# Table-lookup network on one core: the last two body tables in two parts each, and a new place for the late sums

### Which function is being tuned?

```python
emb = jax.vmap(lambda tab, idx: tab[idx])(tables, cat_features)
emb_btd = jnp.transpose(emb, (1, 0, 2))
wide_num = jax.nn.relu(numerical @ w_wide + b_wide)
linear_output = jnp.sum(emb_btd, axis=1) + wide_num
x = jnp.concatenate([numerical, emb_btd.reshape(B, T * D)], axis=1)
x = jax.nn.relu(x @ W1 + b1)
x = jax.nn.relu(x @ W2 + b2)
return jax.nn.sigmoid(x @ W3 + b3 + linear_output)
```

### What was edited?

The body is now a list of parts: 22 whole tables and, for the last two, two halves of 256 samples each, with a semaphore of its own for each part's rows. A half is transposed, copied, summed and multiplied with half the columns. For the late tiles, the identity matmul that adds a tile's rows (`add_tile`) is taken out of `sum_tile`; it is issued after the next tile's transposes, before the second layer, or, for an even tile, after the odd tile's transposes and before the third layer.

```diff
+HALVED = 2
+    PARTS = [(t, 0, CH) for t in ORDER[:-HALVED]] + [(t, lo, lo + CH // 2) for t in ORDER[-HALVED:] for lo in range(0, CH, CH // 2)]
+    LAST = len(PARTS)
-        gathered = {t: sem(f"gathered{t}") for t in ORDER}
+        gathered = [sem(f"gathered{t}_{lo}") for t, lo, hi in PARTS]
...
-            def turn_table(step):
+            def turn_part(i):
+                t, lo, hi = PARTS[i]
+                pe.wait_ge(gathered[i], 16 * by_pool(i))
+                if i >= 2:
+                    pe.wait_ge(copied, i - 1)
+                for c in range(lo, hi):
...
+                    mm = nc.tensor.transpose(turn[i % 2][:, chunk(c)], emb[:, t, c, :], ident[:, :])
                 mm.then_inc(turned, 1)
...
+            def sum_part(i):
+                t, lo, hi = PARTS[i]
+                cols = slice(lo * P, hi * P)
+                for j in range(2):
+                    nc.tensor.matmul(total[j][:, lo // 2 * P:hi // 2 * P], ident[:, :], emb[:, t, lo + j:hi:2, :],
+                                     start=(i == 0), stop=False, skip_group_check=True)
                 wait_w1(t)
-                pe.wait_ge(copied, step + 1)
+                pe.wait_ge(copied, i + 1)
                 for k in range(KH):
+                    mm = nc.tensor.matmul(first_layer[k][:, cols], w1[:, t, chunk(k)], emb_t[:, i % SLOTS, cols],
                                           start=False, stop=False, skip_group_check=True)
                 mm.then_inc(used, 1)
-            for step in range(BODY):
-                turn_table(step)
-                sum_table(step)
+            for i in range(LAST):
+                turn_part(i)
+                sum_part(i)
...
+            def add_tile(n):
+                c, g = divmod(n, LATE)
                 if c >= 2 and g == 0:
                     pe.wait_ge(y_ready, c - 1)
                 nc.tensor.matmul(total_of(c), ident[:, :], emb[:, BODY + g, c, :],
...
             for c in range(CH):
                 n = c * LATE
                 turn_tile(n)
                 if c >= 1:
+                    add_tile(n - 1)
                     layer2(c - 1)
                 sum_tile(n)
                 turn_tile(n + 1)
+                add_tile(n)
                 if c >= 1:
                     layer3(c - 1)
                 sum_tile(n + 1)
+            add_tile(TILES - 1)
             layer2(CH - 1)
             layer3(CH - 1)
...
+            for i, (_, lo, hi) in enumerate(PARTS):
+                cols = slice(lo * P, hi * P)
+                act.wait_ge(turned, i + 1)
...
+                nc.scalar.copy(emb_t[:, i % SLOTS, cols], turn[i % 2][:, cols]).then_inc(copied, 1)
```

More of the change, by code:

```diff
@@ L37, in build, with part_of, by_pool @@
     assert len(ORDER) == BODY and all(t == 0 for t, c in BY_SYNC + BY_SCALAR)
+    PARTS = [(t, 0, CH) for t in ORDER[:-HALVED]] + [(t, lo, lo + CH // 2) for t in ORDER[-HALVED:] for lo in range(0, CH, CH // 2)]
+    LAST = len(PARTS)
     BODY_TILES = [(0, 0)] + [(t, c) for t in ORDER for c in range(CH) if (t, c) != (0, 0) and (t, c) not in BY_SYNC + BY_SCALAR]
-    def by_pool(t):
-        return sum((t, c) not in BY_SYNC + BY_SCALAR for c in range(CH))
+    def part_of(t, c):
+        return next(i for i, (u, lo, hi) in enumerate(PARTS) if u == t and lo <= c < hi)
+    def by_pool(i):
+        t, lo, hi = PARTS[i]
+        return sum((t, c) not in BY_SYNC + BY_SCALAR for c in range(lo, hi))
     rows = tables.rearrange("t v d -> (t v) d")
@@ L204, in _ @@
             gp.wait_ge(first_steps, 3)
-            gather(0, 0, first_row[:, :], gathered[0])
+            gather(0, 0, first_row[:, :], gathered[part_of(0, 0)])
             gp.wait_ge(rows_ready, 1)
             landed = 0
-            last_tile = {t: max(k for k, tile in enumerate(BODY_TILES) if tile[0] == t) for t in ORDER if t != 0}
-            ends = sorted((k, t) for t, k in last_tile.items())
+            last_tile = {part_of(t, c): k for k, (t, c) in enumerate(BODY_TILES) if t != 0}
+            ends = sorted((k, i) for i, k in last_tile.items())
             def pace(k, landed):
@@ L215, in pace @@
                     if landed == len(ends) or ends[landed][0] > k - AHEAD:
-                        t = ends[landed - 1][1]
-                        gp.wait_ge(gathered[t], 16 * by_pool(t))
+                        i = ends[landed - 1][1]
+                        gp.wait_ge(gathered[i], 16 * by_pool(i))
                 return landed
@@ L221, in _ @@
                 landed = pace(k, landed)
-                gather(t, c, column(t, c), gathered[t])
+                gather(t, c, column(t, c), gathered[part_of(t, c)])
             for n in range(TILES):
@@ L252, in _ @@
                                 ident[0:KH + 2, 0:KH + 2]).then_inc(vecs_turned, 1)
-            def turn_table(step):
[L255 to L259, removed]
+            def turn_part(i):
[4 more added lines that the diff above has]
+                for c in range(lo, hi):
                     if (t, c) in fetched:
                         pe.wait_ge(fetched[t, c], 16 * P)
-                    mm = nc.tensor.transpose(turn[step % 2][:, chunk(c)], emb[:, t, c, :], ident[:, :])
+                    mm = nc.tensor.transpose(turn[i % 2][:, chunk(c)], emb[:, t, c, :], ident[:, :])
                 mm.then_inc(turned, 1)
@@ L269, in wait_w1 @@
                     seen.add(part)
[L271 to L275, removed]
+            def sum_part(i):
+                t, lo, hi = PARTS[i]
+                cols = slice(lo * P, hi * P)
+                for j in range(2):
+                    nc.tensor.matmul(total[j][:, lo // 2 * P:hi // 2 * P], ident[:, :], emb[:, t, lo + j:hi:2, :],
+                                     start=(i == 0), stop=False, skip_group_check=True)
                 wait_w1(t)
-                pe.wait_ge(copied, step + 1)
+                pe.wait_ge(copied, i + 1)
                 for k in range(KH):
-                    mm = nc.tensor.matmul(first_layer[k][:, :], w1[:, t, chunk(k)], emb_t[:, step % SLOTS, :],
+                    mm = nc.tensor.matmul(first_layer[k][:, cols], w1[:, t, chunk(k)], emb_t[:, i % SLOTS, cols],
                                           start=False, stop=False, skip_group_check=True)
                 mm.then_inc(used, 1)
-            for step in range(BODY):
-                turn_table(step)
-                sum_table(step)
+            for i in range(LAST):
+                turn_part(i)
+                sum_part(i)
             def turn_tile(n):
@@ L290, in turn_tile @@
                 if n < 2:
-                    pe.wait_ge(copied, BODY - 1 + n)
+                    pe.wait_ge(copied, LAST - 1 + n)
                 else:
@@ L415, in _ @@
             regs = []
[L416 to L421, removed]
+            for i, (_, lo, hi) in enumerate(PARTS):
+                cols = slice(lo * P, hi * P)
+                act.wait_ge(turned, i + 1)
+                if i >= SLOTS:
+                    act.wait_ge(used, i - SLOTS + 1)
+                nc.scalar.copy(emb_t[:, i % SLOTS, cols], turn[i % 2][:, cols]).then_inc(copied, 1)
+                for t, c, b in places[i * ROWS_A_STEP:(i + 1) * ROWS_A_STEP]:
                     if b % REGS == 0:
```

### What does the profiler show before the change?

One profiled execution on the slowest core, in us unless ns is written; L12 is line 12 of the kernel. 1 busy time (PEld: TensorE's weight loads), 2 busy tenths in 40 slices (PEclk: granted clock), 3 DMA queues, 4 the chain that ended last, 5 costly groups with the idle time before them and its releaser, 6 DMA issues.

```text
span 141.9 us, 1840 instructions
## 1 busy us (share of the span) xinstructions
PE 102.1 (72%) x386; PEld 58.2 (41%) x386; DVE 5.9 (4%) x22; ACT 20.5 (14%) x42; POOL 96.4 (68%) x108
## 2 busy tenths in 40 slices
PE   0685299956759595586568559829958989588992
PEld 0215255522435143234224315425444545247880
DVE  2400200000000000000000000000000000001120
ACT  0400011101112011011101101101111111013441
POOL 2777377777777777777777777777777777777100
PEclk9999999999999999999999999987999999999999
DMA  3979933532244545662352441442522532223210
GB/s 90 324 250 299 212 58 60 55 62 58 46 52 62 60 45 60 61 49 61 57 56 62 44 65 46 52 64 56 54 64 41 44 67 58 55 44 55 53 36 19
DMA packets 9246, 10.84 MB, mean 76 GB/s; under 512 B 3018, under 2 KB 7619, under 8 KB 9235
## 3 DMA queue, kind: packets, MB, share of 16 engines
q0 software_dynamic: 3232, 6.63, 32.9%
q1 hardware_dynamic: 4624, 3.80, 8.8%
q10 hardware_dynamic: 1379, 0.29, 1.1%
HBM read 10.45 MB, written 0.26 MB: 75 GB/s over the span
## 4 chain that ended last, share of the span: by engine, by line
POOL 58%; issue 20%; PE 10%; DMA 9%; ACT 1%; DVE 1%; ACTq 0%
POOL emb L198 58%; DMA emb<-in_L_rec_tables,row_idx 7%; PE first_layer L303 3%; PE mlp L315 2%; DMA first_cat<-in_r_cat_features 1%; PE first_layer L279 1%; PE total L309 1%; ACT late_t L428 1%; PE turn L294 1%; PE total L274 1%; PE turn L262 0%; PE total L323 0%; ACT y L437 0%; DVE h L389 0%; DVE cat_lim L349 0%
## 5 line engine op out<-in xcount | busy, mean ns | idle before, releaser
L198 POOL DMA_INDIRECT emb<-in_L_rec_tables,row_idx x100 | 94.4, 944 | 32.4 <-issue 30.2
L279 PE MATMUL first_layer<-emb_t,w 128*128 128x512 f32 x96 | 48.8, 632 | 2.9 <-ACT emb_t L420 2.8
L262 PE MATMUL turn<-ident,emb 128*128 128x128 f32 x96 | 16.4, 296 | 25.7 <-DMA emb<-in_L_rec_tables,row_idx 25.4
L262 PEld LDWEIGHTS turn<-ident,emb 128*128 128x128 f32 x96 | 11.0, 148 | 44.2 <-DMA emb<-in_L_rec_tables,row_idx 42.1
L420 ACT COPY emb_t<-turn 128x512 f32<-128x512 f32 x24 | 14.1, 585 | 103.9 <-PE turn L262 94.6
L274 PE MATMUL total<-emb,ident 128*128 128x256 f32 x96 | 26.5, 401 | 0.0
L279 PEld LDWEIGHTS first_layer<-emb_t,w 128*128 128x128 f32 x96 | 17.3, 198 | 20.8 <-issue 12.7
L274 PEld LDWEIGHTS total<-emb,ident 128*128 128x128 f32 x96 | 17.4, 202 | 1.5
L384 DVE TENSOR_SCALAR h<-first_layer,vec_cols 128x128 f32<-128x128 f32 x4 | 1.4, 351 | 118.8 <-PE first_layer L303 118.8
L303 PE MATMUL first_layer<-late_t,w 128*128 128x128 f32 x32 | 5.4, 292 | 1.2 <-ACT late_t L428 0.8
L303 PEld LDWEIGHTS first_layer<-late_t,w 128*128 128x128 f32 x32 | 4.2, 190 | 2.6 <-ACT late_t L428 2.6
(11 more groups left out here) (35 smaller groups left out, 17.9 us busy)
## 6 DMA issues: line engine op xcount, KB each, us to landing
emb<-in_L_rec_tables SPq DMA_DIRECT2D x256, 0.5 KB
w<-in_L_rec_W SPq DMA_DIRECT2D x2, 1152.0 KB, 13.0
emb<-in_L_rec_tables ACTq DMA_DIRECT2D x128, 0.5 KB
emb<-in_L_rec_tables,row_idx POOLq DMA_INDIRECT x100, 3.5
w<-in_L_rec_W SPq DMA_DIRECT2D x1, 768.0 KB, 5.2
w<-in_L_rec_W SPq DMA_DIRECT2D x1, 256.0 KB, 3.0
out<-y SPq DMA_DIRECT2D x4, 64.0 KB, 1.6
w<-in_L_rec_W ACTq DMA_DIRECT2D x1, 128.0 KB
```

Of the source, the lines that this page charges most:

```text
L198: nc.gpsimd.indirect_dma_start(emb[:, t, c, :], None, rows, bass.IndirectOffsetOnAxis(ap=index, axis=0)).then_inc(landed, 16)
L262: mm = nc.tensor.transpose(turn[step % 2][:, chunk(c)], emb[:, t, c, :], ident[:, :])
L279: mm = nc.tensor.matmul(first_layer[k][:, :], w1[:, t, chunk(k)], emb_t[:, step % SLOTS, :], start=False, stop=False, skip_group_check=True)
```

### How fast was the old version?

| what | before |
| --- | --- |
| median time of 3 runs | 143.94 us |
| the profiled execution's own time | 143.71 us |
| its span | 141.9 us |
| TensorE matmul busy | 102.1 us (72%) |
| GpSimd busy | 96.4 us (68%) |
| ScalarE busy | 20.5 us (14%) |
| VectorE busy | 5.9 us (4%) |
| mean granted TensorE clock (share of full) | 0.988 |
| chain that ended last | GpSimd 58%, issue 20%, TensorE 10%, DMA 9% |

### What was expected?

Gathers set the pace up to about 123.3 us, then TensorE is the limit; 143.94 us less 0.9 for the halves and 0.9 for the moved adds gives 142.2 us, expected 141.7 to 143.0 us.

### Faster or slower?

The kernel now needs 1.1% less time.

The changed kernel takes 142.21 us (median of 4 runs, 141.93 to 142.95) against 143.99 us for the kernel before: ratio 0.9885, 95% interval 0.9843 to 0.9927. Measured again on another occasion it took 142.53 us against 143.62 us, ratio 0.9919 (0.9885 to 0.9952). It is faster, by 1.1 to 1.8 us by the two pairs of medians. Some executions of a kernel run slower than the rest; the ratios leave these out, the medians do not.

What follows compares the result with a forecast made beforehand.

Steps and rivals of the forecast that it cites:

- The adds: Late tiles: an odd tile's add moves into 0.32 us of copy wait, 0.22 us per pair, 0.9 us; the other gives nothing.
- The way to the other side: Halves of 2.2 us start late tiles no earlier than 127.3 us, sigmoid delays each pair: 144.6 us; chance of slower 0.03.
- The halves: Last two body tables: four halves of 1.76 us from 118.53 us end near 125.6 instead of 126.45 us, 0.9 us gained.
- Two halves: Per halved body table: 3.5 us where a whole took 3.15 us, because the copy is no longer fully hidden.
- The late rows: Tile 7 is multiplied near 135.2 us, after its rows land at 133.4 us, so GpSimd does not take the gain back.

### Why was the prediction right: the moved adds as sized, the halves less, and the late rows not on time?

**The main cause.** The change took the time from 143.99 to 142.21 us, and 143.62 to 142.53 us in a second comparison, mainly because the addition of each even late tile's rows now runs while TensorE waits for the next tile's copy. (The late tiles are the eight pieces of 128 rows of the last two tables, worked off one by one, two to a pair.) That took the pace from 2.80 to 2.57 us for each pair of late tiles. With the moved adds alone, the way from the first late transpose to the last sigmoid fell from 13.13 to 12.21 us, by 0.92 us, and the time to 0.991 of before. With the last two body tables in halves and the adds in their old place the time was 0.995 of before, and the late tiles started 0.57 us earlier. Both are clear of 1; which is larger is read from the traces, for the intervals of the two ratios overlap.

**The adds: right.** The forecast was 0.22 us for each of four pairs, 0.9 us; alone they gave 0.92 us in the trace. It was also said that only the adds placed into a copy wait pay, and those put ahead of the second layer do not, because that layer waits for the relu. With only the even tiles' adds moved the pace was the same 2.57 us. The way to the other side that the prediction named, halves of 2.2 us and a sigmoid that delays each pair by what its add gave back, did not come: a half took 1.81 us, and the pace fell.

**The halves: right in mechanism, too large in size.** The forecast was 1.76 us for a half and 0.9 us of earlier start for the late tiles. A half took 1.81 us: the part ahead of its product was sized well (0.84 us, forecast 0.87), the product itself too small (0.97 us, forecast 0.89). Started at 118.53 us as forecast, four halves of this length would have given 0.7 us. Measured from the start of the last gather, the late tiles began 0.57 us earlier with the halves alone, and 0.74 and 1.06 us earlier in two traces of the whole change. The spread comes from where TensorE stood when it reached these tables: the four halves took 7.24 us in all three traces, and the first of them began 12.13, 12.30 and 12.62 us ahead of the last gather. In the trace with the halves alone it had not waited for rows since table 19, at 105.87 us, and came to the first half at 119.70 us with its lag still on it. Whole tables had hidden such lags: with them TensorE waits 1.51 to 1.63 us for the last table's rows.

**What the second halved table costs: foreseen, and real.** Two halves were said to cost more than a whole, because the copy is no longer fully hidden: 3.5 against 3.15 us. They cost 3.62 us. With only the last table halved, the two tables took 6.77 us instead of 7.24 us. A run without the adds of one whole table explains it: that table took 3.15 us with or without them. Its time is that of transposes, copy and product in a row, and the adds only fill the wait; a half has this row of handoffs twice.

**The late rows: the step that failed.** The forecast put the last rows 2.6 us behind their gather, at 133.4 us, and concluded that GpSimd takes nothing back. In the change's second trace TensorE waited 0.29 and 0.28 us for the rows of tiles 5 and 6, the latter 4.36 us behind the start of their gather, and the late tiles took 13.07 us instead of the 12.21 us that TensorE needs by itself. In the first trace they took 12.38 us, because the last tile's rows landed 4.0 us behind the start of their gather, at 135.0 us and not at 133.4 us. Halving one table fewer put TensorE 0.15 us further ahead in the traces beside each other, and the time stayed the same (142.44 against 142.53 us). With the late gathers left out, the late tiles took 12.21 us in the trace, and the change's ratio to before was 0.983 (0.978 to 0.988), which overlaps the interval of the change itself (0.984 to 0.993). So that late rows take back part of the gain is shown by the traces; how much of the time they take is not settled.

**The sum.** 0.92 us of adds and 0.74 us of earlier start, less 0.17 us of late tiles above their own pace (12.38 against 12.21 us), make the 1.49 us by which the first trace of the change is shorter from the last gather to the last sigmoid (7.32 against 8.81 us); the second trace is 1.12 us shorter. The forecast gain was 1.74 us; the medians gave 1.78 and 1.09 us. That the first came so close is partly luck: the traces' part of it is smaller than the forecast, and the start of the last gather alone moves by 1.57 us between traces, through one wait of GpSimd, 1.60 to 3.40 us long, that ends before 18.4 us and that the change does not touch.

**What stays open.** How often late rows bind, and for how long: there are at most two traces of each kernel. Whether one halved table is truly faster than two: the traces say 0.47 us of TensorE's time, the timed runs do not show it, with late rows or without.

### What carries over to other kernels?

Work of an in-order engine that depends on nothing new belongs in the wait for another engine's copy, not behind the product; look for the idle time first, since a move to a place where another wait ends later brings nothing. Splitting a stage so that it can start earlier pays its chain of handoffs once per piece, so split only the piece whose input is really late. When an engine has caught up, look again at how late its input lands at worst, not at the median. And where one early wait shifts everything behind it by as much as the change is worth, compare traces from a point behind that wait.

### What did the runs show of the hardware that was not expected?

In the chains of these traces, from about 100 us on, the same gather of 128 rows of 512 bytes lands 2.5 to 4.5 us after it starts (2.46 us before the change, 4.49 us in the first trace behind it); over the whole execution the page of the kernel after has a median of 3.6 us. In the kernel after, TensorE's waits for rows of 3.08, 3.06 and 0.56 us end at 95.28, 105.08 and 115.53 us, about 10 us apart. The windows of the kernel after (us, then busy time by engine, granted clock, DMA share, GB/s):

```profile
112.00:114.00 2.00, 2.00 (x10) 1.26 (x9) 0.00 (x0) 0.59 (x1) 1.45 (x2) 1.00 1.12 66
114.00:116.00 2.00, 1.44 (x7) 0.61 (x6) 0.00 (x0) 0.00 (x0) 1.39 (x3) 1.00 0.23 66
```

Between 112 and 114 us the DMA engines are busy five times as long as in the two microseconds behind it, for the same 66 GB/s; the rows that TensorE waited for until 115.53 us were on their way then. The cause was not tried. The Trainium skill, "DMA: Bandwidth & Descriptors", section "Anatomy of one DMA — SWDGE (gpsimd) path", gives about 2.0 us plus the bytes at 436 GB/s for a DMA issued from GpSimd; an estimate from that page for 64 KB is 2.15 us. The shortest landings here, 2.5 us, come near it; the 4.36 us for which the changed kernel waited does not.

TensorE's clock after an idle stretch differed from run to run. In the trace with the halves alone TensorE idled 3.18 us before 105.87 us and was then granted half clock:

```profile
104.00:106.00 2.00, 0.13 (x1) 0.13 (x2) 0.00 (x0) 0.00 (x0) 1.39 (x3) 0.87 0.55 65
106.00:108.00 2.00, 2.00 (x7) 1.79 (x8) 0.00 (x0) 0.59 (x1) 1.50 (x2) 0.50 0.28 67
```

0.50 is the 1.2 GHz level. In the changed kernel's trace TensorE idled 3.06 us before 105.08 us and the granted clock stayed at 1.00 from 104 to 108 us. The Trainium skill, "TensorE: Matmul & The Clock Gate", section "Part 1: The HAM clock gate (the "warmup" mystery)", says that the clock follows how busy the engine has been lately; the half clock behind 3.18 us of idling is in keeping with that. Which way an idle stretch of about 3 us falls, no trace here says: with the moved adds alone the clock fell to 0.50 behind 3.04 us.
